# A two-head scan kernel: C's products moved between the outputs, scans and first sums reordered

## What was changed

In VectorE's list, `token_products` of the next phase's first head moves from behind that phase's first half scan to the place between the two image outputs of the phase before it. In the middle phases and the last, `token_weights` of the first head moves in between the two half scans, and `weights_block` behind the second; in the middle phases both stood behind `carried` and the biases before. In the first phase the second half scan moves behind the weights. In the second head, the first half scan moves ahead of `token_weights`, and outside the first phase `turned_factors` moves behind `token_weights`. In TensorE's list, the second head's first `chunk_sums` moves from behind the first head's `from_states` to ahead of them.

```diff
                 if first(i):
                     turned_factors(i, 0)
-                scan(i, 0, 0)
-                token_products(i, 0)
-                scan(i, 0, 1)
-                if first(i) or last_phase(i):
+                    scan(i, 0, 0)
+                    token_products(i, 0)
 
                     token_weights(i, 0)
+                    weights_block(i, 0)
+                    scan(i, 0, 1)
+                else:
+                    scan(i, 0, 0)
+                    token_weights(i, 0)
+                    scan(i, 0, 1)
                     weights_block(i, 0)
...
-                if not first(i) and not last_phase(i):
-                    token_weights(i, 0)
-                    weights_block(i, 0)
                 factors(i, 1)
                 if first(i):
                     rescaled(1)
                 token_products(i, 1)
-                turned_factors(i, 1)
-                if first(i):
-                    group_variance(1, P_SUMS2, V_VAR2)
-                token_weights(i, 1)
                 scan(i, 1, 0)
                 if first(i):
+                    turned_factors(i, 1)
+                    group_variance(1, P_SUMS2, V_VAR2)
+                    token_weights(i, 1)
                     scaled(1)
+                else:
+                    token_weights(i, 1)
+                    turned_factors(i, 1)
                 weights_block(i, 1)
                 scan(i, 1, 1)
...
                 output(i, i % XB, 0)
                 if more:
                     turned_factors(i + 1, 0)
+                    token_products(i + 1, 0)
                 output(i, i % XB, 1)
...
                 within(i, 0, 1, last)
+                chunk_sums(i, 1, 0)
                 turn_c(i, 1)
                 for half in range(2):
                     from_states(i, 0, half)
                 last = four(r_drained, i * R_U + 4)
-                chunk_sums(i, 1, 0)
```

## The computation

```python
def _selective_scan(x, dt, A, Bt, Ct, D):
    dA = jnp.exp(dt[:, :, None, :] * A[None, :, :, None])
    dB = dt[:, :, None, :] * Bt
    def step(h, inp):
        dA_t, dB_t, x_t, C_t = inp
        h = dA_t[:, :, None, :] * h + dB_t[:, :, None, :] * x_t[..., None]
        y_t = jnp.einsum('bhds,bhs->bhd', h, C_t)
        return (h, y_t)
    _, ys = lax.scan(step, h0, inputs)
    return jnp.moveaxis(ys, 0, -1) + D[None, :, None, None] * x
...
xz = silu(in_proj(gn(x)));  x_ssm, res, gate = split(xz)      # gn: group norm
xf = silu(depthwise_conv(x_ssm));  dt, B_t, C_t from dbc_w @ xf
y = unpermute(_selective_scan(permute(xf), permute(dt), ...))
out = x + silu(out_proj(y * silu(gate) + res))
```

## The kernel as it stood

| | |
|---|---|
| median of 3 runs | 919.77 us (917.68 to 921.0) |
| the profiled execution's own time | 919.02 us |
| its span in the trace | 917.2 us |
| mean granted TensorE clock | 0.916 |
| TensorE busy (matmul) | 772.2 us, 84% |
| VectorE busy | 608.5 us, 66% |
| ScalarE busy | 509.0 us, 55% |
| GpSimd busy | 375.1 us, 41% |
| chain that ended last | TensorE 60%, VectorE 21%, ScalarE 9% |

### One profiled run, no edit

The page is one execution under the profiler, slowest core; times in us unless marked ns, Lnnn a source line. Parts: engine busy times, 40 slices in busy tenths (PEclk is TensorE's granted clock), DMA queues, the critical chain, the costliest instruction groups (busy, mean ns, idle before and its releaser), DMA issues.

```text
span 917.2 us, 10602 instructions
## 1 busy us (share of the span) xinstructions
PE 772.2 (84%) x3678; PEld 479.0 (52%) x3678; DVE 608.5 (66%) x1097; ACT 509.0 (55%) x954; POOL 375.1 (41%) x325
## 2 busy tenths in 40 slices
PE   2689565999789996999789995999789996887896
PEld 1365454645465564556554564556554564544552
DVE  5799587375875759485854758485754758288734
ACT  6775563377527853576428762675428762464242
POOL 2486005740287007840486008830586008620330
PEclk9689767899889998999789998999789998989799
DMA  9725622374438262546339263646239233654222
GB/s 335 307 92 181 162 56 102 111 186 121 175 131 225 69 230 108 140 152 173 135 118 248 54 222 118 141 151 188 110 123 242 66 119 124 162 160 136 84 100 92
DMA packets 97303, 136.37 MB, mean 149 GB/s; under 512 B 56793, under 2 KB 73826, under 8 KB 93154
## 3 DMA queue, kind: packets, MB, share of 16 engines
q1 hardware_dynamic: 83216, 99.45, 35.8%
q0 software_dynamic: 12288, 35.80, 12.2%
q10 hardware_dynamic: 1746, 0.45, 0.3%
HBM read 83.11 MB, written 53.61 MB: 149 GB/s over the span
## 4 chain that ended last, share of the span: by engine, by line
PE 60%; DVE 21%; ACT 9%; issue 4%; DMA 3%; SPq 1%; POOL 1%; ACTq 0%; DVEq 0%; POOLq 0%
PE pj L1419 25%; PE pj L1541 9%; PE pj L1496 8%; PE tp L1439 5%; DVE big L1177 4%; PE tp L1441 4%; DVE big L1182 3%; PE pj L1508 3%; PE st L1471 3%; DVE mblk L1198 2%; ACT big L661 2%; ACT xf L637 2%; PE tp L1531 2%; DMA xb<-in_x 2%; DVE xf L1036 2%
## 5 line engine op out<-in xcount | busy, mean ns | idle before, releaser
L1419 PE MATMUL pj<-xb,inw 128*128 128x512 f32 x768 | 355.6, 615 | 2.3 <-ACT rs L720 2.3
L460 POOL DMA_INDIRECT xt_scratch<-stage,idx x128 | 180.4, 1410 | 381.3 <-DVE stage L1042 342.6
L1419 PEld LDWEIGHTS pj<-xb,inw 128*128 128x128 f32 x768 | 146.5, 197 | 171.7 <-issue 159.6
L474 POOL DMA_INDIRECT crow<-yt_scratch,idx x128 | 132.7, 1037 | 102.5 <-DMA yt_scratch<-rs 62.3
L1036 DVE SCALAR_TENSOR_TENSOR xf<-xs,small,xf 128x1024 f32<-128x1024 f32 x64 | 83.9, 1322 | 59.9 <-ACT xf L630 58.4
L1496 PE MATMUL pj<-xp,mblk 128*128 128x128 f32 x512 | 78.4, 322 | 50.6 <-DVE mblk L1198 50.6
L1541 PE MATMUL pj<-gt,outw 128*128 128x512 f32 x256 | 118.2, 593 | 0.6 <-DVE gt L1215 0.6
L1496 PEld LDWEIGHTS pj<-xp,mblk 128*128 128x128 f32 x512 | 76.2, 236 | 59.8 <-issue 55.4
L686 ACT COPY rs<-pj 128x512 f32<-128x512 f32 x64 | 32.9, 599 | 124.1 <-PE pj L1508 124.1
L699 ACT ACTIVATE gt<-pj,pcur 128x512 f32<-128x512 f32 x64 | 41.6, 687 | 95.4 <-PE pj L1419 95.3
L1221 DVE SCALAR_TENSOR_TENSOR xb<-xb,pcur,rs 128x1024 f32<-128x1024 f32 x32 | 41.1, 1284 | 59.4 <-ACT rs L730 59.4
(11 more groups left out here) (256 smaller groups left out, 1097.3 us busy)
## 6 DMA issues: line engine op xcount, KB each, us to landing
xb<-in_x SPq DMA_DIRECT2D x16, 1024.0 KB, 6.8
xp<-xt_scratch SPq DMA_DIRECT2D x16, 1024.0 KB, 9.0
crow<-cd_scratch SPq DMA_DIRECT2D x16, 1024.0 KB
yt_scratch<-rs SPq DMA_DIRECT2D x16, 1024.0 KB, 4.5
out<-xb SPq DMA_DIRECT2D x16, 1024.0 KB, 7.3
gt<-in_x SPq DMA_DIRECT2D x4, 1024.0 KB, 11.9
big<-in_x SPq DMA_DIRECT2D x4, 1024.0 KB, 14.0
xp<-in_x SPq DMA_DIRECT2D x2, 1024.0 KB, 20.3
```

What stands on the lines that cost most here:

```text
L460: pool.indirect_dma_start(out=xt_d.ap(), out_offset=bass.IndirectOffsetOnAxis(ap=idx[:, k:k + 1], axis=0), in_=v(stage, (nt * H + h) * ROW ...
L474: pool.indirect_dma_start(out=v(crow, k * NB * P, (1, NB * P)), out_offset=None, in_=yt_d.ap()[0:(h + 1) * N], in_offset=bass.IndirectOffs ...
L1419: last = nc.tensor.matmul(o[:, :], v(inw, ct * 3 * C + col + ot * P, (1, P)), x_view(par, b, ct, nt * HALF, HALF), start=(ct == 0), stop=( ...
```

## Timing with the edit

The edit saved 4.8% of the run time.

The kernel with the change took 875.15 us (median of 4 runs, 872.62 to 877.73) against 919.76 us: the ratio is 0.9517, with a 95% interval of 0.9481 to 0.9553. The forecast was 841 us, 826 to 866. The time fell by 45 us instead of 79. The profiled execution took 873.79 us, and its span is 872.0 us.

A forecast was written before the change was run, and what follows sets the result against it. TensorE was taken to bound the middle phases. Waits of 10.1 less 1.5, plus 4 for the clock, give 12.6 us in six phases, 76 us; first and last phases perhaps 3 more: from 919.8 to 841 us, range 826 to 866.

The forecast's parts named there:

- First wait: TensorE's 6.8 us wait per middle phase for the first head's weights: weights ready near 443, some 1 us may stay.
- Second wait: TensorE's 3.3 us wait per middle phase for the second head's half scan: it vanishes, as sums and half scan move ahead.
- 10.1 less 1.5 of waits left: TensorE's two waits for VectorE in each middle phase, 10.1 us, less 1.5 us of waits expected to remain.
- The clock's return of 4 us a phase: TensorE's matmuls behind the two waits run slow; an estimated 4 us a phase comes back with the clock.
- Six phases: The saving of 12.6 us was counted in each of six middle phases, 76 us.
- The first phase and the last: Outside the middle phases: the last, with the products gone from its path, and the first give perhaps 3 us together.
- The way to the other side: C's rows land late, VectorE stalls between outputs, second output, scan and second head's weights slip each phase: 925 us.

## Looking back

### Why the prediction was wrong

- **The forecast and its main cause.** The forecast was 841 us, and the kernel took 875. The two waits that it set out to remove did vanish. TensorE then ran into GpSimd, which has to scale x for the phase after next behind 16 scatters of the next phase's rows. Those scatters start when VectorE has added the biases, 15.8 us after the phase's first chunk sums, before and after the change alike. TensorE waits 4.6 us for the scaled x in each of five phases. With the bias additions moved ahead of the weights block, so that the scatters start 10.1 us after these sums, the kernel took 837.95 us. Most of the missing gain thus hung on when GpSimd starts. In the two profiles the spans differ by 35.7 us: 27.9 of them lie in the five phases, 3.5 in phase 6, which has no projection, and 0.7 in the last. The other 3.6 lie ahead of these phases, where the two kernels execute the same instructions, so they cannot be put down to the biases.
- **First wait: right.** The prediction had the first head's weights near 443 us, before the gates end, by taking the products and the biases with the carried states out of their way. Counted on the trace of before, where the same phase lies 13.5 us later than in the new one, they came at 442.8. Of the 1 us of wait that it left for ScalarE's draining of the gate products, 0.5 appeared.
- **Second wait: right in place, worth nothing here.** The wait of 3.3 us for the half scan is gone. But with the second head alone put back as it was, the kernel took 869.0 us, not slower than the whole change. The first head's part thus brings all of the kept gain without it: products between the outputs, weights ahead of the biases and the carried states.
- **The step that failed: "10.1 less 1.5 of waits left".** The prediction took 8.6 us a phase off, so it counted every microsecond that TensorE no longer waits for VectorE as a microsecond of the phase. The idle time of TensorE fell by 4.9 us a phase, from 10.87 to 5.96. The trace of before held the answer: GpSimd had the first image scaled at 477.7 and TensorE wanted it at 483.3. The change takes out 15.1 us in front of this point. The slack of 5.5 us and the 5.0 us by which the scatters ran shorter cover 10.5 of them, and the rest is the new wait of 4.6. The prediction put the biases "behind the weights", and did not ask who waits for the biases.
- **The clock's return of 4 us a phase: too large.** Matmuls shortened by 1.5 us a phase (91.39 to 89.93). The slow stretches behind the two old waits went away, and one behind the new wait came. For 4.0 us after the wait the granted clock averages 0.57, near 1.2 of 2.4 GHz, and the 56 matmuls there take 26.00 us instead of 24.30 (26.00 to 26.95 in the five phases). With the biases early the clock stays full and 3.4 us come back (91.39 to 87.95). The size was also read from one of the two slowest of these phases (104.4 us, while the mean is 102.3): there the eight gate matmuls behind the second wait took 5.83 us, but in two of the five phases before the change they took 3.70.
- **"Six phases": five.** The phase without a projection ahead lost its waits too, but then waited 10.6 us for gathered rows, the end of the same list on GpSimd. It gave 5.6 us.
- **The first phase and the last: more than the 3 us of the forecast.** The stretch ahead of the middle phases is 3.9 us shorter and the last phase 3.8. The 3.9 is hardly more than the 3.6 by which two profiles of the same instructions differ there, so it is not shown to be the change's.
- **The way to the other side did not come.** The prediction's strongest case against itself was that C's rows land late and stall VectorE between the outputs. They were there: VectorE waited for them for 1.2 us in the whole run.

```profile
DVE big L1165 <- DMA crow<-cd_scratch: 1.2, 1, 1.2
```

### What to carry to other kernels

Before adding up the waits that a reordering removes from the busiest engine, look at what that engine needs next from every other engine, and how long that had been ready. The smallest such slack caps the gain, unless the other engine's own list gets earlier or shorter as well; here it was 5.5 us, and a list that ran 5.0 us shorter. An instruction that is cheap and waits for no one can still start the longest list of another engine, so place it by who waits for it, as the three bias additions here. When work is moved on GpSimd, look at what VectorE executes at the new place as well as at what is waited for.

### What the runs showed of the hardware

VectorE and GpSimd hold each other up. A `TENSOR_TENSOR` of 128x2048 takes 2.28 us. When it started 0.6 us into four scalings of x on GpSimd, which stood there in the middle of the scatters, it took 6.24 us. It ended at 454.08 while the scalings ended at 451.94, so nearly its whole length followed them. With the biases early as well, one started 0.56 us before the four scalings, while GpSimd executed a scatter. It took 7.42 us and also ended 2.14 us after the scalings (454.94 against 452.80). The reverse shows in the changed kernel, in GpSimd's scatters beside the same kind of instruction (the second fence is VectorE):

```profile
440.75 2.19 POOL L460 DMA_INDIRECT xt_scratch<-stage,idx  x1 [0.30 <-issue]
443.24 0.96 POOL L460 DMA_INDIRECT xt_scratch<-stage,idx  x1 [0.30 <-issue]
...
447.04 2.20 POOL L460 DMA_INDIRECT xt_scratch<-stage,idx  x1 [0.30 <-issue]
```

```profile
439.82 2.28 DVE L1177 TENSOR_TENSOR big<-big,bc 128x2048 f32<-128x2048 f32 x1
...
446.12 2.28 DVE L1198 TENSOR_TENSOR mblk<-m,cst 128x2048 f32<-128x2048 f32 x1
```

A scatter's issue takes 0.96 us by itself. Both that began during VectorE's instruction ended 0.84 us after its end (442.94 against 442.10, 449.24 against 448.40), so nearly all of a scatter's own time came after it. This is why the 16 scatters took 28.7 us in the phase before and 23.7 with the change: before, six of them were held up (1.94 to 3.56 us each), with the change four (1.54 to 2.20), and each of the ten ended 0.83 to 0.89 us after such an instruction of VectorE with two inputs.

The Trainium skill, page "SBUF — State Buffer", section "Who interferes with whom", states that a VectorE instruction with two inputs in SBUF contends with a GpSimd instruction that reads SBUF. The 6.24 us agree with it.

TensorE's clock fell after a short wait. In the changed kernel, the first 4 us of matmuls behind the wait of 4.58 us, and the rest of that row:

```profile
459.30:463.30 4.00, 4.00 (x6) 1.70 (x7) 0.00 (x0) 0.98 (x2) 3.53 (x4) 0.57 0.47 71
463.30:485.00 21.70, 21.70 (x52) 9.59 (x51) 12.41 (x19) 16.15 (x21) 17.43 (x15) 1.00 0.74 198
```

The column behind GpSimd's is the granted clock. A wait of 4.6 us thus cost 1.7 us more in the matmuls behind it. Not every wait did: before the change, TensorE waited 3.25 us for the second head's half scan in each of six phases, and the eight gate matmuls behind it took 5.40 to 5.84 us in three of them and 3.70 in the other three, as here:

```profile
368.48 1.09 PE L1471 MATMUL st<-xp,bblk 128*64 128x128 f32 x16 [3.25 <-DVE hs L1109]
369.50 3.70 PE L1419 MATMUL pj<-xb,inw 128*128 128x512 f32 x8
```
